# Text attention of an encoder kernel: a softmax slot takes four row strips of one column half, with the products by key and by query interleaved in four banks

**Profiler page.** How to read it: one execution, slowest core, us unless ns; L and a number is a source line. 1 busy time by engine, 2 the same in 40 slices (tenths; PEclk the granted TensorE clock), 3 DMA queues, 4 the chain that set the end, 5 groups by cost and what they waited for, 6 DMA issues and landing times. The chain is left out here.

```text
span 1544.5 us, 19305 instructions
## 1 busy us (share of the span) xinstructions
PE 1295.7 (84%) x7198; PEld 913.7 (59%) x7198; DVE 779.6 (50%) x1935; ACT 513.2 (33%) x1121; POOL 245.7 (16%) x248
## 2 busy tenths in 40 slices
PE   5885789999999999998689898851888988989992
PEld 3663456565656575655435455431787878878892
DVE  2785455665747474745634545551534435444440
ACT  1110334334343424342124443310534335343430
POOL 2000000110101010101100022224022222222222
PEclk9886689999999999999879998965899999989996
DMA  3062000003000300000140001112134242342314
GB/s 90 22 203 53 1 1 1 1 1 100 1 1 2 99 1 1 1 1 0 55 210 12 21 35 42 39 41 88 53 66 94 57 100 57 69 91 57 87 24 101
DMA packets 57724, 76.39 MB, mean 49 GB/s; under 512 B 11360, under 2 KB 51552, under 8 KB 57056
## 3 DMA queue, kind: packets, MB, share of 16 engines
q1 hardware_dynamic: 44080, 57.94, 12.4%
q0 software_dynamic: 11904, 15.31, 5.8%
q10 hardware_dynamic: 1648, 1.90, 0.4%
HBM read 49.62 MB, written 28.66 MB: 51 GB/s over the span
## 5 line engine op out<-in xcount | busy, mean ns | idle before, releaser
L1705 POOL DMA_INDIRECT mixed_rows<-shared,token_of x64 | 103.0, 1610 | 358.4 <-DVE shared L1799 187.3
L1745 PE MATMUL banks<-w_proj_hi,gelu_hi 128*120 128x256 f32 x512 | 147.6, 288 | 10.2 <-DVE shared L1799 10.2
L1745 PE MATMUL banks<-w_proj_hi,gelu_lo 128*120 128x256 f32 x512 | 145.3, 284 | 0.0
L1745 PE MATMUL banks<-w_proj_lo,gelu_hi 128*120 128x256 f32 x512 | 145.3, 284 | 0.0
L869 DVE TENSOR_REDUCE neg_max<-banks 128x8 f32<-128x1024 f32 x64 | 78.2, 1222 | 132.1 <-PE banks L572 132.1
L1730 PE MATMUL banks<-x_expertT_hi,w_fc_hi 128*128 128x480 f32 x256 | 106.4, 416 | 34.5 <-ACT gelu_raw L1780 29.1
L630 PE MATMUL banks<-h1T,w 128*128 128x512 f32 x256 | 126.7, 626 | 0.5 <-ACT h1T L776 0.5
L1780 ACT ACTIVATE gelu_raw<-banks 128x480 f32<-128x480 f32 x128 | 71.6, 559 | 164.7 <-issue 156.7
L1833 DVE TENSOR_TENSOR gelu_lo<-gelu_raw,gelu_hi 128x480 fp32r<-128x480 f32 x128 | 84.3, 658 | 83.3 <-ACT gelu_hi L1782 83.3
L641 PE MATMUL banks<-w,ff1T 128*128 128x256 f32 x512 | 121.4, 384 | 0.8 <-ACT ff1T L782 0.8
L641 PEld LDWEIGHTS banks<-w,ff1T 128*128 128x128 f32 x512 | 94.5, 190 | 17.8 <-issue 4.6
(11 more groups left out here) (236 smaller groups left out, 2308.4 us busy)
## 6 DMA issues: line engine op xcount, KB each, us to landing
w<-in_L_txt_W SPq DMA_DIRECT2D x8, 1024.0 KB, 7.8
w_raw<-in_L_ffn_c_fc SPq DMA_DIRECT2D x8, 1024.0 KB, 7.5
w_raw<-in_L_ffn_c_proj SPq DMA_DIRECT2D x8, 1024.0 KB, 7.7
dispatched<-zero_rows SPq DMA_DIRECT2D x4, 1950.0 KB, 12.6
shared<-dispatched SPq DMA_DIRECT2D x16, 487.5 KB, 5.3
mixed_rows<-hidden SPq DMA_DIRECT2D x24, 128.0 KB, 1.8
tok_x<-in_x SPq DMA_DIRECT2D x8, 256.0 KB, 3.6
out<-mixed_rows SPq DMA_DIRECT2D x2, 768.0 KB, 7.4
```

Of the source, the lines that this page charges most:

```text
L1705: pool.indirect_dma_start(out=s["acc"], out_offset=bass.IndirectOffsetOnAxis(ap=TI[:, n % 4, t:t + 1], axis=0), in_=YO[:, n % 2, t, :], in ...
L1745: last = nc.tensor.matmul(ps[0:CT, 5 + t % 2, 0:D], GH[x][:, h, m, t * CT:(t + 1) * CT], PJ[e % 2][y][:, m, :], start=((m, x, y) == (0, 0, ...
```

**Timings so far.**

| what | before |
|---|---|
| time, median of 3 runs (range) | 1546.35 us (1544.58 to 1547.54) |
| profiled execution: its time, its span | 1546.5 us, 1544.5 us |
| TensorE (PE) busy, whole span | 1295.7 us (84%) |
| VectorE (DVE) busy, whole span | 779.6 us (50%) |
| ScalarE (ACT) busy, whole span | 513.2 us (33%) |

**Computes.**

```python
def _block(h, p):
    wq, wk, wv, wc, w1, bb1, w2, bb2, gg1, e1, gg2, e2 = p
    def heads(w):
        return (h @ w).reshape(B, n, H, KD).transpose(0, 2, 1, 3)
    Q, K, V = (heads(wq), heads(wk), heads(wv))
    scores = jnp.einsum('bhqk,bhlk->bhql', Q, K) / np.sqrt(KD)
    attn = jax.nn.softmax(scores, axis=-1)
    out = jnp.einsum('bhql,bhlv->bhqv', attn, V)
    out = out.transpose(0, 2, 1, 3).reshape(B, n, d) @ wc
    h = _layernorm(h + out, gg1, e1)
    ff = jax.nn.relu(h @ w1 + bb1) @ w2 + bb2
    return _layernorm(h + ff, gg2, e2)
```

**Modification.** A slot now holds the heads of four row strips in one column half. Its matmuls stand in two groups: by-key products of strips 0 and 1 beside the next slot's by-query products of strips 2 and 3, with their shifts; then the values of the slot before it; then the by-query products of strips 0 and 1 beside the by-key products of strips 2 and 3. So the values come one slot later, and their eight matmuls go to four column strips in turn instead of two. The order of the work on all engines moves with it: output projection, h1_columns and, on VectorE, heads_out, residual2 and norm2 come later; the K and Q projections are taken apart, and the plain copy of Q is signalled ahead of the masked ones.

```diff
     BA, BB, BC, BE, BD = 0, 2, 4, 5, (6, 7)
-    BV = (BD[0], BA + 1)
+    BV = (BA, BA + 1)
...
             def h_columns(t, j):
                 if t >= 2:
                     pe.wait_ge(g["txt_out"], START + G * (t - 2) + j + 1)
-                    if j == 0:
-                        pe.wait_ge(g["z2_done"], START + G * (t - 2) + G)
-                pe.wait_ge(g["ht_done"], START + G * t + j)
+                    if j < 2:
+                        pe.wait_ge(g["z2_done"], START + G * (t - 2) + 3 + j)
+                pe.wait_ge(g["ht_done"], START + G * t + j - 1)
                 for c in range(DC):
-                    last = nc.tensor.transpose(ps[:, BD[1], c * P:(c + 1) * P], Hst(Hs, tile_of(t, j), c), ident)
+                    last = nc.tensor.transpose(ps[:, BD[j % 2], c * P:(c + 1) * P], Hst(Hs, tile_of(t, j), c), ident)
...
-            def qk_columns(t, dc):
-                pe.wait_ge(g["v_done"], START + G * t + G)
-                pe.wait_ge(g["ht_done"], START + G * t + G)
-                for i, bank in ((1, BA + dc), (0, BD[dc])):
-                    for c in range(DC):
-                        last = nc.tensor.matmul(ps[:, bank, :], w_of(t)["qkv"][:, c, i, dc * P:(dc + 1) * P], hT[:, c, :], start=(c == 0), stop=(c == DC - 1))
-                    last.then_inc(g["qk_mm"], 1)
-
-            def scores(t, sl):
-                j, p = sl // 2, sl % 2
+            def k_columns(t, dc):
+                if dc == 0:
+                    pe.wait_ge(g["v_done"], START + G * t + G)
+                    pe.wait_ge(g["ht_done"], START + G * t + G)
+                    if t > 0:
+                        pe.wait_ge(g["exp_done"], START + 2 * NS * t)
+                for c in range(DC):
+                    last = nc.tensor.matmul(ps[:, BB + dc, :], w_of(t)["qkv"][:, c, 1, dc * P:(dc + 1) * P], hT[:, c, :], start=(c == 0), stop=(c == DC - 1))
+                last.then_inc(g["qk_mm"], 1)
+
+            def q_columns(t, dc):
+                for c in range(DC):
+                    last = nc.tensor.matmul(ps[:, BD[dc], :], w_of(t)["qkv"][:, c, 0, dc * P:(dc + 1) * P], hT[:, c, :], start=(c == 0), stop=(c == DC - 1))
+                last.then_inc(g["qk_mm"], 1)
+
+            def score(t, sl, i):
+                j, c, r = sl // 2, sl % 2, 32 * i
+                return nc.tensor.matmul(ps[:, BA + i % 2, (i // 2) * 256:(i // 2 + 1) * 256], QT[r:r + 32, c, j * P:(j + 1) * P],
+                                        K2[r:r + 32, c, j, :, :].rearrange("p e l -> p (e l)"), start=True, stop=True)
+
+            def scores_upper(t, sl):
+                if sl < 2:
+                    pe.wait_ge(g["q_done"], START + 2 * t + sl + 1)
+                    pe.wait_ge(g["k2_done"], START + 2 * t + sl + 1)
+                for i in (2, 3):
+                    last = score(t, sl, i)
                 if sl == 0:
-                    pe.wait_ge(g["q_done"], START + 2 * t + 2)
-                    pe.wait_ge(g["k_done"], START + 2 * t + 2)
-                for c in range(DC):
-                    for x in range(2):
-                        r = 32 * (2 * p + x)
-                        last = nc.tensor.matmul(ps[:, BA + x, c * 256:(c + 1) * 256], QT[r:r + 32, c, j * P:(j + 1) * P],
-                                                K2[r:r + 32, c, j, :, :].rearrange("p e l -> p (e l)"), start=True, stop=True)
+                    last.then_inc(g["strips_mm"], 1)
+
+            def scores_lower(t, sl):
+                if sl == 0:
+                    pe.wait_ge(g["strips_mm"], START + NS * t + t + 1)
+                for i in (0, 1):
+                    last = score(t, sl, i)
                 last.then_inc(g["s_mm"], 1)
+
+            def score_by_key(t, sl, i):
+                j, c, r = sl // 2, sl % 2, 32 * i
+                nc.tensor.matmul(ps[:, BB + i % 2, (i // 2) * 256:(i // 2 + 1) * 256], KT[r:r + 32, c, j * P:(j + 1) * P],
+                                 Q2[r:r + 32, c, j, :, :].rearrange("p e l -> p (e l)"), start=True, stop=False)
+
+            def shift(t, sl, i):
+                c, r = sl % 2, 32 * i
+                return nc.tensor.matmul(ps[:, BB + i % 2, (i // 2) * 256:(i // 2 + 1) * 256], SEL[r:r + 32, c, :],
+                                        NMT[r:r + 32, sl % 2, :, :].rearrange("p e l -> p (e l)"), start=False, stop=True)
 
...
-            def scores_by_key(t, sl):
-                j, p, n = sl // 2, sl % 2, NS * t + sl
+            def slot(t, sl):
+                n = NS * t + sl
                 pe.wait_ge(g["shiftT_done"], START + n + 1)
-                for c in range(DC):
-                    for x in range(2):
-                        r = 32 * (2 * p + x)
-                        nc.tensor.matmul(ps[:, BB + x, c * 256:(c + 1) * 256], KT[r:r + 32, c, j * P:(j + 1) * P],
-                                         Q2[r:r + 32, c, j, :, :].rearrange("p e l -> p (e l)"), start=True, stop=False)
-                    for x in range(2):
-                        r = 32 * (2 * p + x)
-                        last = nc.tensor.matmul(ps[:, BB + x, c * 256:(c + 1) * 256], SEL[r:r + 32, c, :],
-                                                NMT[r:r + 32, :, :].rearrange("p e l -> p (e l)"), start=False, stop=True)
-                        if c == DC - 1:
-                            last.then_inc(g["st_mm"], 1)
+                if sl < 2:
+                    pe.wait_ge(g["q2_done"], START + 2 * t + sl + 1)
+                if sl == 0:
+                    pe.wait_ge(g["k2_done"], START + 2 * t + 2)
+                    pe.wait_ge(g["k_done"], START + 2 * t + 2)
+                else:
+                    pe.wait_ge(g["exp_done"], START + 2 * n)
+                for i in (0, 1):
+                    score_by_key(t, sl, i)
+                if sl + 1 < NS:
+                    scores_upper(t, sl + 1)
+                for i in (0, 1):
+                    last = shift(t, sl, i)
+                last.then_inc(g["strips_mm"], 1)
+                if sl > 0:
+                    values(t, sl - 1)
+                pe.wait_ge(g["strips_mm"], START + n + t + 2)
+                if sl + 1 < NS:
+                    scores_lower(t, sl + 1)
+                for i in (2, 3):
+                    score_by_key(t, sl, i)
+                for i in (2, 3):
+                    shift(t, sl, i).then_inc(g["st_mm"], 1)
 
             def values(t, sl):
-                j, p, n = sl // 2, sl % 2, NS * t + sl
+                j, c, n = sl // 2, sl % 2, NS * t + sl
                 pe.wait_ge(g["heads_read"], START + G * t + j)
                 pe.wait_ge(g["v_done"], START + G * t + j + 1)
                 pe.wait_ge(g["exp_done"], START + 2 * n + 2)
-                for b in range(4):
-                    for x in range(2):
-                        i = 2 * p + x
-                        c, e = b // 2, b % 2
+                for e in range(2):
+                    for i in range(4):
+                        b = 2 * (i // 2) + e
                         to = ps[32 * i:32 * i + 32, BC, c * 256:(c + 1) * 256].rearrange("p (q e l) -> p q e l", e=2, l=32)[:, :, e, :]
-                        last = nc.tensor.matmul(to, VA[:, t % 2, j, c * 8 + 2 * i + e, :], PR[:, n % 2, x, b * P:(b + 1) * P].rearrange("p (q l) -> p q l", l=32),
+                        last = nc.tensor.matmul(to, VA[:, t % 2, j, c * 8 + 2 * i + e, :], PR[:, n % 2, i % 2, b * P:(b + 1) * P].rearrange("p (q l) -> p q l", l=32),
                                                 start=True, stop=True, tile_position=(0, 32 * i))
                 last.then_inc(g["pv_mm"], 1)
...
                 shift_columns(t, 3)
                 up(u, 7)
-                scores_by_key(t, 3)
-                scores(t, 4)
+                slot(t, 3)
+                out_project(t, 0)
                 down(u, 0, 0)
-                values(t, 3)
-                h1_columns(t, 0)
 
                 shift_columns(t, 4)
                 down(u, 0, 1)
-                scores_by_key(t, 4)
-                scores(t, 5)
+                slot(t, 4)
+                down(u, 1, 0)
+
+                shift_columns(t, 5)
+                h1_columns(t, 0)
+                down(u, 1, 1)
+                slot(t, 5)
                 out_project(t, 1)
-                down(u, 1, 0)
-                values(t, 4)
-
-                shift_columns(t, 5)
-                down(u, 1, 1)
-                scores_by_key(t, 5)
-                scores(t, 6)
                 down(u, 2, 0)
-                values(t, 5)
-                h1_columns(t, 1)
 
                 shift_columns(t, 6)
                 down(u, 2, 1)
-                scores_by_key(t, 6)
-                scores(t, 7)
-                out_project(t, 2)
+                slot(t, 6)
                 down(u, 3, 0)
                 down(u, 3, 1)
-                values(t, 6)
 
                 more = t + 1 < STEPS
                 shift_columns(t, 7)
+                h1_columns(t, 1)
+                slot(t, 7)
                 if more:
```

(175 more changed lines are left out.)

**Effect.** The kernel needs nearly the same time, 0.45% more.

The changed kernel is slower, by a little: 1553.32 us (median of 15 runs, 1546.57 to 1564.96) against 1546.41 us (median of 15, 1542.94 to 1552.49), a ratio of 1.0045 with a 95% interval of 1.0024 to 1.0066. The profiled execution took 1560.65 us, 7 us over that median, so losses read from its trace are larger than the median's.

The account below looks back on a forecast made before the run. TensorE was taken as nearly always busy in the text phase, VectorE close behind. Gains of 5.5 us less losses of 4.9 net 0.6 to 1 us a step, times seven about 6 us: 1540 us, between 1514 and 1562.

Parts of the forecast that it names:

- A slot saves 0.55 us: In each text-phase slot, four row strips save 0.2 us on strip matmuls and four column strips 0.35 us on values.
- All eight slots save it, and the first scores win 1.1 us: Per step, slots save 4.4 us, and first scores waiting only for plain Q give back about 1.1 us: 5.5 together.
- VectorE's later norms cost 4.9 us a step: At the step boundary, second, third and fourth h_columns wait 1.7, 2.9, 0.9 us for norms, less 0.6: about 4.9 us.
- Nothing else changes, and TensorE's clock stays as it is: Across the kernel: no term was given for the clock, and the first step stays as it is.
- The other side would come from strips that gain nothing: Text phase: four strips give TensorE almost nothing, VectorE waits stay, steps some 2.5 us longer, about 1563 us; slower 0.32.

**Why the prediction was right and wrong.**

The main cause of the slowdown is the new order around the step boundary: TensorE now waits for VectorE's layer norms there, 0.53, 0.69 and 2.73 us in each of six boundaries, and its clock falls to half behind those waits. A boundary takes 27.0 us instead of 18.1. Reordering calls of VectorE (and two small ones of GpSimd), with the new slots kept, removed all three waits, held the clock at full speed in the profiled execution's boundaries, and brought the kernel from 1553.3 to 1516.2 us, 1.8% below the kernel before. So the change is faster once these waits are gone, and the order of calls around the slots is what made the kernel slower.

The sum forecast 5.5 us won and 4.9 us lost a step, 1540 us in all, and called faster the likelier side; the measured 1553.3 us lies in the range of 1514 to 1562 us, on the other side. The step that failed is the fourth below: the new waits were priced at full clock, and the fall of the clock was put at nothing. Point by point:

- *A slot saves 0.55 us.* Right in sum: strips and values went from 2.61 to 2.07 us. The parts are other than estimated, 0.1 us for the strips instead of 0.2, and 0.4 for the values instead of 0.35. The values' eight matmuls now go to four column strips in turn and take 0.57 us instead of 1.0. This is what the Trainium skill says in "TensorEngine Tiling (Array Packing)", section "Key Properties": different tiles can load weights and multiply in parallel; the trace agrees with that, 0.57 against 1.0 us.
- *All eight slots save it, and the first scores win 1.1 us.* Over-sized. The last slot of a step has no next slot to share its strips with: with the three waits removed, its by-key products take 1.48 us in two groups instead of 1.29, and the first scores of a step, now in two groups as well, 1.27 us instead of 1.06. Where the wait of 1.62 us stood ahead of the first scores, two waits for ScalarE of 0.26 and 0.56 us stand now. With the three waits for VectorE removed, a step is 4.7 us shorter than before (66.8 against 71.5), not 5.5; that still holds a wait of 0.87 us that came in their place.
- *VectorE's later norms cost 4.9 us a step.* Right in sum: with six matmuls put into the longest wait, two boundaries kept the full clock and took 24.8 us, against 20.2 us with the three waits removed, so 4.6 us. The waits of the second, third and fourth h_columns were put at 1.7, 2.9 and 0.9 us. At full clock they are 0.69, 2.7 to 2.9 and 1.02, and a wait of 0.53 us at the values was not foreseen, so part of the agreement is luck. The losses were counted in seven steps; the waits stand in six boundaries. The reason was the predicted one. In the trace VectorE sits idle for 4.28 us, waiting for an output projection that TensorE has put behind a transpose that itself waits for VectorE.
- *Nothing else changes, and TensorE's clock stays as it is.* This step failed: the prediction has no term for the clock, and priced the losses at full clock. In the kernel before, the boundary runs at a granted clock of 1.00; after, at 0.76 to 0.93, and an output projection takes 1.91 us in the slow stretch and 1.03 us behind it. That is the step from 2.4 to 1.2 GHz. On average it costs 26.96 less the 24.83 us at full clock, 2.1 us a boundary in the profiled execution, where the prediction had a net gain of 0.6 to 1 us a step. The Trainium skill, "TensorE: Matmul & The Clock Gate", Part 1, says of this gate that the throttled state is the default and activity releases it; the trace agrees: the clock falls behind or in the new waits, as at 425.8 us, and is back at full speed after a stretch of projections without such a wait, before 440.0. Moving one VectorE call in the kernel before, which made six waits of 2.9 us, cost 33.6 us, not 17.
- *The other side would come from strips that gain nothing.* Wrong rival: it was named with 1563 us, but the strips and values gained what was forecast, and the loss came from the waits and the clock. Its 2.5 us a step does not follow from the prediction's own terms either: with the 4.4 us of the slots gone, 5.5 less 4.9 us becomes a loss of 3.8.

The balance of a step in the profiled execution: outside the boundary 6.7 us won, part of it values and an output projection that moved into the boundary; in the boundary 2.1 us for that work and the smaller new delays, 4.6 us of waits and 2.1 us of half clock. That is 2.1 us lost, six times; the first step won 3.2 us ahead of its first up, where the prediction saw no change, and the last step lost 1 us. At the end of the text phase that execution is 10 us behind (the next phase's first matmul starts at 767.55 us instead of 757.33); its other 4 us come in phases that the change leaves alone. The median run lost 7 us. Over the 15 runs the four slowest, 1557 to 1565 us, have a mean granted clock of 0.888 to 0.891, the others, up to 1554 us, 0.900 to 0.905. How the half clock divides over the boundaries of the median run was not measured.

**What to carry to other kernels.**

When a faster stage changes the order on the engine next to it, follow each of that engine's calls to the first instruction that waits for it, and look for pairs of engines that hold each other up in turn: here a new order of VectorE's calls was worth 37 us, where the whole change had been forecast to bring 6. Price a new wait on TensorE with the work behind it at half clock as well as at full clock: six waits of 2.9 us cost 33.6 us. Filling the longest wait with matmuls whose result nobody reads left the time where it was (1551.5 us against 1553.3), since VectorE was late anyway and the clock had mostly fallen before.

**What the runs showed of the hardware that was not expected.**

Short waits were enough for the clock to fall. In four of the six boundaries in the changed kernel's profiled execution it fell when TensorE had stood idle only for 0.49 and 0.53 us, among 32-row products, values and transposes: a third wait, of 0.69 us, was just beginning or still ahead. The projection behind it took 2.00 us, where the kernel before takes 1.03 us. The same waits did not always have the same effect: in the other two boundaries the clock held through them and fell in the wait of 2.73 us, and with that longest wait removed alone, the boundaries of one execution ran at 0.85 to 0.92. With only the 0.49 us kept, and one wait of 0.87 us behind the transposes in place of the others, the clock stayed at 1.00 in all six. Whether such short waits would do the same among the old two-strip slots is open: there only a wait of 2.9 us was tried.

Matmuls on different row strips do not all start in program order. In the kernel before, by-query products of the next slot start at 402.60 us, ahead of by-key products at 402.92 that the program has before them, so part of what four strips were to bring was there already. That every engine runs its instructions in program order is too strong for such matmuls.
